# The variances of a layer norm's first stage, on ScalarE in place of VectorE

## What was changed

The variance of a pair is an activation of ScalarE with function Copy, scale 1/D and bias EPS, in place of VectorE's tensor_scalar. On ScalarE it stands at odd tiles, between `high_parts(t - 2)` and `values_out(t)`; on VectorE it stood at even tiles, behind `low_parts(t - 2)`. The statistics of a pair now wait for the variance four pairs earlier, whose buffer they overwrite.

```diff
                     if 2 * i in pieces:
                         dve.wait_ge(x_in[pieces.index(2 * i)], 16)
+                    if i >= 4:
+
+                        dve.wait_ge(a_var, i - 3)
                     nc.vector.bn_stats(pair_stats[:, i % 4, :],
                                        xs[:, 2 * i:2 * i + 2, :].rearrange("p t d -> p d t")).then_inc(a_norm, 1)
-
-                def variance(i):
-
-                    dve.wait_ge(a_norm, i + 1)
-                    if i >= 4:
-
-                        dve.wait_ge(a_rstd, i - 3)
-                    nc.vector.tensor_scalar(pair_var[:, i % 4, :],
-                                            pair_stats[:, i % 4, :].rearrange("p (t k) -> p t k", k=3)[:, :, 2],
-                                            1.0 / D, EPS, ALU.mult, ALU.add).then_inc(a_var, 1)
...
                 statistics(0)
-                variance(0)
...
                 statistics(1)
-                variance(1)
...
                     if t >= 2:
                         low_parts(t - 2)
-                    if t % 2 == 0 and t // 2 + 2 < pairs_in:
-                        variance(t // 2 + 2)
...
+                def variance(i):
+
+                    act.wait_ge(a_norm, i + 1)
+                    if i >= 4:
+
+                        act.wait_ge(a_rstd, i - 3)
+                    nc.scalar.activation(pair_var[:, i % 4, :],
+                                         pair_stats[:, i % 4, :].rearrange("p (t k) -> p t k", k=3)[:, :, 2],
+                                         ACT.Copy, bias=EPS, scale=1.0 / D).then_inc(a_var, 1)
...
                 x_high(0)
+                variance(0)
                 for c in range(DC):
                     high_weights(c)
                 x_high(1)
+                variance(1)
                 for t in range(TILES + 2):
                     if t >= 2:
                         high_parts(t - 2)
+                    if t % 2 == 1 and t // 2 + 2 < pairs_in:
+                        variance(t // 2 + 2)
                     if t < TILES:
                         values_out(t)
```

## What the kernel has to compute

```python
def _layernorm(x, axis=-1, eps=1e-05):
    m = jnp.mean(x, axis=axis, keepdims=True)
    v = jnp.var(x, axis=axis, keepdims=True)
    return (x - m) / jnp.sqrt(v + eps)

qkv = x @ W_attn                       # x is layer-normed, W_attn is 256 x 576
q, k = _apply_rope(q, sin, cos), _apply_rope(k, sin, cos)
scores = jnp.einsum('bkgqd,bkld->bkgql', qg, k) / D_K ** 0.5
probs = jax.nn.softmax(scores, axis=-1)
ctx = jnp.einsum('bkgql,bkle->bkgqe', probs, v)
x = x + (ctx @ W_out + b_out)
x = x + ffn(_layernorm(x))             # base + shared + top-2 routed
```

## Baseline

| What | Value |
|---|---|
| time, median of 3 runs | 1220.28 us (1217.15 to 1221.63) |
| the profiled execution, time | 1219.84 us |
| its span | 1217.6 us |
| busy over the span: TensorE, VectorE, ScalarE, GpSimd | 1164.8, 853.9, 981.3, 817.1 us |
| 30 to 40 us: TensorE, VectorE, ScalarE, GpSimd busy | 8.55, 10.00, 4.90, 7.72 of 10 us |
| 60 to 70 us: the same | 8.73, 7.87, 5.65, 10.00 of 10 us |
| first matmul of attention (L913) | at 94.83 us |
| 95 to 115 us: granted TensorE clock | 0.50 of full speed |
| VectorE, variance (L413), 0 to 150 us | 16 instructions, mean 875 ns |
| ScalarE, a 128x4 activation (L1041), 0 to 150 us | 3 instructions, mean 215 ns |

### Its profile

One profiled execution on the slowest core, in us unless ns is written; L12 is line 12 of the kernel. 1 busy time (PEld: TensorE's weight loads), 2 busy tenths in 40 slices (PEclk: granted clock), 3 DMA queues, 4 the chain that ended last, 5 costly groups with the idle time before them and its releaser, 6 DMA issues. The chain is left out here.

```text
span 1217.6 us, 19594 instructions
## 1 busy us (share of the span) xinstructions
PE 1164.8 (96%) x5896; PEld 498.6 (41%) x5896; DVE 853.9 (70%) x1255; ACT 981.3 (81%) x2025; POOL 817.1 (67%) x844
## 2 busy tenths in 40 slices
PE   6885999999999999999999999999999999999897
PEld 5872223333333333333333333333333333333664
DVE  6987656777777777777777777777776777773586
ACT  3444778999999999999989899999999999998242
POOL 5770887777777777777777777777777777778220
PEclk9995989999999999999999999999999999999999
DMA  8853111111111111111111111111111111100011
GB/s 255 254 182 113 34 28 41 41 42 41 41 42 40 40 39 42 36 37 36 40 40 38 42 42 41 41 41 41 41 41 41 41 41 38 32 3 2 18 61 61
DMA packets 58361, 66.17 MB, mean 54 GB/s; under 512 B 25249, under 2 KB 35730, under 8 KB 58258
## 3 DMA queue, kind: packets, MB, share of 16 engines
q1 hardware_dynamic: 57698, 64.15, 18.8%
q10 hardware_dynamic: 560, 0.79, 0.2%
HBM read 49.17 MB, written 15.73 MB: 53 GB/s over the span
## 5 line engine op out<-in xcount | busy, mean ns | idle before, releaser
L1120 DVE TENSOR_REDUCE negm<-ps 128x1 f32<-128x1024 f32 x512 | 625.1, 1223 | 293.5 <-PE ps L913 293.5
L842 POOL TENSOR_TENSOR key_sums<-key_sums,probs 128x512 f32<-128x512 f32 x384 | 490.4, 1277 | 222.1 <-ACT probs L1082 212.2
L1082 ACT ACTIVATE probs<-ps 128x512 f32<-128x512 f32 x1024 | 558.4, 603 | 80.8 <-PE ps L928 75.0
L941 PE MATMUL ps<-probs,values 128*64 128x512 f32 x2048 | 554.7, 620 | 1.2 <-ACT probs L1082 0.8
L1032 ACT ACTIVATE ps<-ps,negm 128x1024 f32<-128x1024 f32 x256 | 279.7, 1093 | 12.9 <-DVE negm L1120 12.9
L913 PE MATMUL ps<-k,q 48*128 48x512 f32 x1024 | 259.8, 507 | 20.3 <-ACT ps L1032 17.4
L913 PEld LDWEIGHTS ps<-k,q 48*128 48x128 f32 x1024 | 97.4, 188 | 432.5 <-issue 253.1
L928 PE MATMUL ps<-q,k 50*128 50x512 f32 x1024 | 209.3, 405 | 0.3 <-ACT probs L1082 0.2
L941 PEld LDWEIGHTS ps<-probs,values 128*64 128x64 f32 x2048 | 107.6, 136 | 161.0 <-ACT probs L1082 94.8
L965 PE MATMUL ps<-wo_h,late 128*128 128x256 f32 x512 | 123.6, 307 | 0.0
L839 POOL TENSOR_TENSOR key_sums<-probs 128x512 f32<-128x512 f32 x64 | 81.6, 1275 | 54.1 <-ACT probs L1082 54.1
(11 more groups left out here) (88 smaller groups left out, 901.1 us busy)
## 6 DMA issues: line engine op xcount, KB each, us to landing
q<-qk_parts SPq DMA_DIRECT2D x384, 64.0 KB, 2.4
qk_parts<-late SPq DMA_DIRECT2D x16, 512.0 KB, 3.9
k<-qk_parts SPq DMA_DIRECT2D x64, 128.0 KB
k<-qk_parts SPq DMA_DIRECT2D x64, 64.0 KB
q<-shift_rows SPq DMA_DIRECT2D x256, 2.0 KB
out_dram<-values SPq DMA_DIRECT2D x16, 256.0 KB, 2.1
xs<-in_L_attn_x_dram SPq DMA_DIRECT2D x7, 512.0 KB, 6.0
probs<-in_x_dims_dram SPq DMA_DIRECT2D x5, 512.0 KB, 5.5
```

Source lines behind the costliest of these rows:

```text
L842: nc.gpsimd.tensor_tensor(total, total, new, ALU.add).then_inc(b_sum, 1)
L941: mm = nc.tensor.matmul(ps[h * DV:(h + 1) * DV, bank_ctx, :], values[:, rows, g * DV:(g + 1) * DV], probs[:, n % RING, h, :], start=(kt == ...
L1082: nc.scalar.activation(probs[:, n % RING, h, :], ps[:, bank_scores(n, h), :], ACT.Exp).then_inc(b_exp2, 1)
L1120: nc.vector.tensor_reduce(negm[:, pb % 4, j % TPB:j % TPB + 1], ps[:, bank:bank + 2, :], AX.XY, ALU.max, negate=True).then_inc(b_max, 1)
```

## Timing with the edit

Faster: a run takes 0.51% less time than it did.

| | before | after |
|---|---|---|
| time, median of 20 runs each | 1219.16 us (1217.15 to 1222.91) | 1212.78 us (1210.84 to 1217.56) |
| the profiled execution, time | 1219.84 us | 1215.03 us |
| its span | 1217.6 us | 1212.8 us |
| first matmul of attention | 94.83 us | 91.55 us |
| from there to the end of the span | 1122.77 us | 1121.25 us |

The ratio is 0.9949, with a 95% interval of 0.994 to 0.9957: about 6 us faster. A second measurement, with 6 runs of the changed kernel, gave 1220.50 and 1214.55 us, a ratio of 0.995 (0.9935 to 0.9965).

What follows compares the result with a forecast made beforehand. VectorE, then a loop behind it, was taken to bound the first stage: 3.5 us from about 8 pairs plus 1 us elsewhere, 4.5 us in all with nothing after changed, giving 1215.8 us, between 1211.5 and 1219.5 us.

Steps and rivals of the forecast that it cites:

- the three outcomes that were named: Time of the whole kernel: faster by over 0.5%, chance 0.27; within 0.5%, 0.68; slower by over 0.5%, 0.05.
- VectorE bounds the first half of the first stage: From 30 to 60 us VectorE has no idle time; the variance holds it 1.14 us of each 4.76 us pair.
- another loop stands behind VectorE: First stage: products, GpSimd's sum, transposition, next projection but one; keeps a pair at about 4.32 us, read from 85.56 to 89.88.
- eight pairs give 3.5 us: First stage, where VectorE has no idle time: about 8 pairs, each shorter by 0.44 us, give 3.5 us.
- No gain while GpSimd is full: Four pairs around 60 to 75 us, where splitting the output weights keeps GpSimd busy 10.00 of 10 us: nothing gained.
- the 1 us that was allowed for: First stage: one or two late variances and the start may give another 1 us.
- ScalarE's part costs nothing: First stage: ScalarE takes on 16 times about 0.2 us, which falls into its waits for TensorE.
- 4.5 us earlier at the start of attention, and nothing after it takes that back: Sum of the first stage's gains, 4.5 us; attention begins when that stage ends, and the lead is kept.
- The way to a slower end: First stage's last third: store waits grow a few us, TensorE stays longer at its lower clock after hand-over; about 1224 us.

## Afterwards

### Why the prediction was right in direction and small by over a quarter

The forecast was 1215.8 us, between 1211.5 and 1219.5 us, from 1220.28 us before: 4.5 us faster. Measured were 1212.78 us against 1219.16 us, 6.4 us faster. That the time lies within the range is in part luck: the first stage gave 1.2 us less than forecast, and what follows it, put at nothing, about 3 us more. The likeliest of the three outcomes that were named, within 0.5%, was missed by a hair: the median is faster by 0.51%, with an interval from 0.43 to 0.60%.

The main cause of the measured outcome, as far as the runs settle it, is that VectorE's variance, two elements per partition, was held by GpSimd's instructions on an engine that had no idle time. Beside GpSimd's subtraction it took 1.23 us, with GpSimd idle 0.17 us. Taking it off VectorE shortened a pair of tiles from 4.76 to 4.51 us and let attention begin at 91.55 in place of 94.83 us, and the median fell from 1219.16 to 1212.78 us. With VectorE's instruction put back beside ScalarE's, the pair took 4.75 us and attention began at 95.50 us. With the variance left on VectorE, but reading PSUM, the instruction took 0.15 us, the pair 4.50 us, and attention began at 91.59 us. This explains the first stage, 3.3 of the 6.4 us. In time, the changed kernel with VectorE's instruction put back was only 2.15 us faster than the kernel before, and the kernel that read PSUM 3.72 us, or 4.88 us when measured again.

Point by point:

- *VectorE bounds the first half of the first stage, and its variance is held up by GpSimd.* Right, by the two runs just told.
- *A pair falls from 4.76 to 4.32 us, because another loop stands behind VectorE; eight pairs give 3.5 us.* The loop was there, the size was off: the pair fell to 4.51 us, and nine pairs gave 2.3 us. The 4.32 us had been read from a stretch at the stage's end in which no statistics are taken. Elsewhere the statistics stand between the products and the low parts, and TensorE's transposition waits for the low parts. With the low parts put ahead of the statistics the pair did take 4.32 us, and attention began at 90.10 us.
- *No gain while GpSimd is full.* Right: the changed kernel's lead, taken at VectorE's product of the same tile, was 2.82 us where the stretch with GpSimd full sets in and 2.79 us near its end. The pair in which it begins gave 0.87 us, which had not been foreseen as such; with the last pairs, and 0.33 us lost at the start, it makes about the 1 us that was allowed for.
- *ScalarE's part costs nothing.* Right: 16 activations of 204 ns, while ScalarE's wait for TensorE ahead of the values fell from 28.8 to 16.6 us.
- *4.5 us earlier at the start of attention, and nothing after it takes that back.* This is the step that failed in its size, in both halves. The start came 3.28 us earlier, because a pair got shorter by 0.25 us and not by 0.44. Nothing took that back, but the rest, which the sum put at nothing, was 1.52 us shorter in the profiled execution (1121.25 against 1122.77 us). From 130 to 210 us TensorE's granted clock was 0.96 of its full speed after the change and 0.91 before; it has two levels, 2.4 and 1.2 GHz, so a smaller mean is more time at the lower one. The engine had been short of work ahead of such a fall: in the changed kernel it was busy for 3.31 of 5 us from 130 us on, and from 135 to 140 us the mean clock was 0.66. Over eight profiled executions of six kernels, two of them profiled twice, a lower clock in that stretch always went with a longer rest, 1120.4 us at 0.98 and 1125.6 us at 0.87; no run changed the clock alone, so that it is the cause is argued. The forecast counted all of this as unchanged.
- *The way to a slower end, longer waits for stores and a longer time at the lower clock.* The wait for a store did grow, from 2.41 to 3.15 us; the clock of the profiled execution went the other way. That such a fall can go with a cost of this size was seen elsewhere: with the low parts put ahead of the statistics, one execution of six, at 0.87 in that stretch, took 1217.9 us, and the others 1209.89 to 1212.27 us.

What stays open: the medians fell by 6.4 us, the start of attention by 3.3 us. The other 3 us or so lie behind the start of attention, where executions of one kernel differ by several us with the clock: the twenty of the changed kernel run from 1210.84 us, at a mean clock of 0.983, to 1217.56 us, at 0.975. The changed kernel, profiled twice, had 0.96 and 0.91 in the 80 us from 130 us on, and 1121.25 and 1122.92 us behind the start; so the profiled 1.52 us isn't a fixed part of the change. Sixteen further activations on ScalarE did not shorten it (1217.07 against 1215.62 us without them). But in all four measurements with ScalarE's variance the median gained 1.9 to 5.1 us more than the start of attention, and in all three with VectorE's variance and the statistics in PSUM only -0.2 to 0.75 us; even with VectorE's instruction put back beside ScalarE's, which began attention 0.67 us later, the kernel was 2.15 us faster than the kernel before. Among executions on one chip with the same mean clock, 0.985, the difference shrinks: one of the changed kernel ended 4.85 us before the kernel before, one with the statistics in PSUM 4.36 us. So something else that comes with the variance on ScalarE, or goes with the statistics in PSUM, isn't ruled out, and no run separates the two from each other or from the clock.

### What to carry to other kernels

A tiny instruction with a long busy time deserves a look at what the neighbouring engine was doing: if its end follows that engine's ends, move its operand or its engine, and its work needn't shrink. Before the gain of a freed engine is counted, the next loop has to be read from a stretch that holds all of the loop's instructions, or it will look shorter than it is. A gain of a few us at the start of a stage in which TensorE's clock still falls and rises isn't carried to the end one for one, and wants many runs.

### What the runs showed of the hardware that had not been expected

- The hold of VectorE's instruction is entered as busy time, not as a wait: 0.1 us of idle time stood before 14.0 us of variances of 875 ns, whose own work is 0.15 to 0.17 us.
- In all fifteen variances that met an instruction of GpSimd it was VectorE's that ended late, 0.02 to 0.03 us behind GpSimd's; GpSimd's subtraction took 1.28 us both with the variance on VectorE and without.
- In the 80 us from 130 us on, two executions of the same kernel differed in granted clock by 0.05, and in the rest by 1.67 us (changed kernel) and 1.91 us (statistics in PSUM).
